# Two projection stages of a graph-attention kernel: store rings of 6 and 10 buffers, loops written out, stores and row counts in another order

## The chip, the cores and the metric

One core of one Trainium2 chip runs the whole program. The metric is the device time of one execution in microseconds. Before the change it is 6261.07 us, the median of three runs (6257.98 to 6265.99).

## The reference

`x` holds 6250 nodes of 256 features, and 200,000 edges (`src`, `dst`, sorted by `dst`) join them. With `xn = layernorm(x)`:

```python
x = x + gnn(xn, src, dst) + mix(xn[None])[0]      # gnn: two graph-attention layers
x = x + ffn(layernorm(x)[None])[0]                # ffn: 8 experts, weighted by a softmax of the mean row

def gat_layer(x, W, a_l, a_r, b, src, dst, n):    # called twice by gnn: 2 heads of 128, then 1 of 256
    z = (x @ W).reshape(n, heads, d)
    el, er = einsum('nhd,hd->nh', z, a_l), einsum('nhd,hd->nh', z, a_r)
    e = leaky_relu(el[src] + er[dst], 0.2)
    alpha = segment_softmax(e, dst)
    return segment_sum(z[src] * alpha[:, :, None], dst) + b
```

Between the two layers there is a `relu`. `mix` is an attention with second-order features over all nodes. Only the making of `z` is touched here: once from `xn` (first stage) and once from the hidden row of layer one (second projection).

## The kernel before

The program is a row of stages with a barrier between them: a first stage, the softmax over edges of layer one, the gathers of layer one, the second projection, the softmax and the gathers of layer two, and the experts. A stage starts when every engine has finished the one before it.

Nodes lie in NT = 50 tiles of 128 rows. `X` is the whole input in on-chip memory (6.4 MB), `acc` the accumulator that holds it; `ztab` and `xtab` are tables in device memory, 50 tiles of 128 KB each.

**First stage (`first_stage`, L159 to L581).** Two things run side by side.

The projection handles the 50 tiles in order. For tile j, ScalarE normalises it into `xs` (L541), TensorE transposes it (`turn`, L479), ScalarE copies the transpose to `xT` (L546), TensorE multiplies by `wz` (`project`, L487), and ScalarE copies out 4 terms to `elr` (L550) and 256 columns to `zs` (L553). SyncE stores `zs` to `ztab` (L315). `xs`, `xT` and `zs` have two buffers each, so z_out of tile j waits for the store of tile j-2 (L552). The loops run in pairs of tiles with a register as the index; a helper `gated` puts a semaphore wait against a register and a semaphore increment of its own before an instruction. ScalarE does tiles 0 to 7, then the root of tiles 10 to 49 (`roots(2, ...)`, L523), which ends with a wait for VectorE's `shifts(2, ...)` (L338, L339). It then issues two small transfers (`neighbours`, L528) and goes on with tiles 8 to 19. Then come three stores (`index_rows`) and tiles 20 to 49, and last eight copies of transposed weights (L581). TensorE does tiles 0 to 19, then 26 transposes of edge rows into `e_pp` (L504), which need VectorE to empty `e_pp` (L426), and then the other tiles.

The edge work sits on GpSimd and VectorE. GpSimd issues 26 indirect gathers (`e_dx`, `e_dstf`, L265), then 50 more in five groups of ten (L270). The groups alternate between two buffers (`ex` and `r_g`), so group 2 waits until VectorE has counted group 0 (`s_u`, L269), group 3 until it has counted group 1, and group 4 until it has counted group 2. VectorE, in order: statistics of `X`, a wait for the 26 gathers (L407), index arithmetic (L408 to L421) with `shifts(2)` inside it, copies out of `e_pp` (L426), the comparisons `same`, `starts`, `chain` (L429 to L432), small biases (L435 to L439), the five group counts (L445, L446, four instructions for each), `first_edge` (L448 to L453), and last `ends` (L455 to L457). Only the counts free the gather buffers.

SyncE issues its transfers strictly in the order of its program: loads, three zero fills of 832 KB (`er`, L291, L294), weights, a small table `block_of` that is stored and, after a wait for that store, loaded back (L304 to L306), all of `X` to `xtab` in one transfer of 6.4 MB (L309), one tile to `qtab` (L310), and only then the 50 stores of z (L315).

**Second projection (`second_projection`, L1474 to L1591).** VectorE makes the hidden tile in three instructions (`hidden`, L1518 twice, L1522), TensorE transposes (L1547), ScalarE copies (L1573), TensorE multiplies (L1554), ScalarE copies z to `z_zs` (L1578), and VectorE then copies the terms (`terms`, L1526). The orders of the engines are fixed: VectorE does hidden(j+2), terms(j); TensorE turn(j+1), project(j); ScalarE transposed(j+1), z_out(j). Again two buffers, loops over pairs with registers, and `gated`.

Of the kernel before, what the change touches and what calls it, by code (L numbers as in the profile page):

```python
# [12 lines left out]
P = 128  # L13
# [23 lines left out]
UNITS = (STEPS + UA - 1) // UA  # L37
SLOTS = 4
# [122 lines left out]
def first_stage(nc, sb, pb, sem, gated, ident, iota, acc, st, elr, ztab, qtab, xtab, mix, keep, D, T, bias, x, src, dst, W1, al1, ar1, b1, b2,  # L161
# [3 lines left out]
    with ctx:  # L165
# [10 lines left out]
        xs, xT, zs = t("xs", [P, 2, C]), t("xT", [P, 2, 2, P]), t("zs", [P, 2, C])  # L176
# [24 lines left out]
        J = T["ends"][:, 0:NG * P].rearrange("p (k e) -> p k e", e=P)  # L201
# [18 lines left out]
        s_zd = [sem(f"p_z_stored{u}") for u in range(2)]  # L220
# [3 lines left out]
        with nc.Block() as block:  # L224
# [49 lines left out]
            def _(sp):  # L274
# [15 lines left out]
                sp.wait_ge(s_zero, 1)  # L290
                sp.dma_start(D["er1"].rearrange("(p c) h -> p (c h)", c=COLS), zero[:, :]).then_inc(s_ez, 16)  # L291
                for h in range(2):
                    half = D["er2"][h * P * COLS // 2:(h + 1) * P * COLS // 2, :]
                    sp.dma_start(half.rearrange("(p c) h -> p (c h)", c=COLS // 2), zero[:, :]).then_inc(s_ez, 16)  # L294
# [12 lines left out]
                for n in range(parts):  # L307
                    sp.wait_ge(s_x[n], 32 if n == parts - 1 else 16)
# [9 lines left out]
                sp.wait_ge(s_x0, 32)  # L318
                for u in range(2):
                    sp.wait_ge(s_zd[u], PAIRS * 16)  # L320

            @block.vector
            def _(dve):
# [109 lines left out]

                dve.wait_ge(s_bias, 5 * 16)
# [6 lines left out]
                for g in range(NT // NG):  # L441
                    cut = slice(g * NG, g * NG + NG)
                    dve.wait_ge(s_gr[g % 2], 16 * NG * (g // 2 + 1))
                    for op, to in ((ALU.is_lt, less), (ALU.is_equal, equal)):
                        ch.link(dve.tensor_tensor(J, GR[g % 2][:, :, :], bcast(T["node"][:, cut], P), op))  # L445
                        ch.link(dve.tensor_reduce(to[:, cut], J, AX_X, ALU.add))  # L446
                    dve.sem_inc(s_u, 1)
# [7 lines left out]
                ch.link(dve.tensor_tensor(T["ends"][:, :], dx[:, 2:2 + COLS], dx[:, 1:1 + COLS], ALU.not_equal))  # L455
                ch.link(dve.tensor_scalar(T["ends"][:, :], T["ends"][:, :], -BIG, None, ALU.mult))
                ch.link(dve.tensor_reduce(T["chain"][:, 1:2], T["ends"][:, :], AX_X, ALU.add))  # L457
# [3 lines left out]
            def _(pe):  # L461
                pe.wait_ge(s_id, 4)
                pe.sem_inc(s_t, 2)
                pe.sem_inc(s_elr, 2)
                pe.sem_inc(s_zc, 2)
# [24 lines left out]
                def pairs(first, last_):  # L490
                    with pe.Fori(first, last_) as i:
                        for u in range(2):
                            turn(i * 2 + (u + 1), 1 - u)
                            project(i * 2 + u, u)
# [24 lines left out]
            def _(act):  # L519
# [19 lines left out]
                def normalised(j, u):  # L539
                    gated(act, "act", s_t, j + 1)  # L540
                    act.activation(xs[:, u, :], X[:, bass.ds(j, 1), :].rearrange("p a c -> p (a c)"), ACT.Identity,  # L541
                                   scale=rs[:, bass.ds(j, 1)], bias=shift[:, bass.ds(j, 1)]).then_inc(s_xs, 1)

                def transposed(j, u):
                    act.wait_ge(s_t, j + 3)
                    act.copy(xT[:, u, :, :], pT[u][:, :, :]).then_inc(s_xt, 1)  # L546

                def z_out(j, pair, u):
                    act.wait_ge(s_z, j + 1)
                    act.copy(elr[:, bass.ds(j, 1), :].rearrange("p a c -> p (a c)"), pZ[u][:, C:C + 4]).then_inc(s_elr, 1)  # L550
                    if pair is not None:
                        act.wait_ge(s_zd[u], pair * 16)  # L552
                    act.copy(zs[:, u, :], pZ[u][:, 0:C]).then_inc(s_zc, 1)  # L553

                normalised(0, 0)
                normalised(1, 1)
# [1367 lines left out]
```

## Time and profile before

| what | value |
|---|---|
| time of the profiled execution | 6261.69 us |
| its span, first to last instruction | 6260.0 us |
| median of the three runs | 6261.07 us |
| first stage | 0 to 184.8 us of the span |
| second projection | about 2651 to 2762 us |
| PE / DVE / ACT / POOL busy over the span | 81% / 58% / 44% / 53% |

The busy shares are averages over stages with different limits, so they say little of a stage of 185 us. Times in the views are us from the start of the span; PE is TensorE, DVE is VectorE, ACT is ScalarE, POOL is GpSimd and SP is SyncE. The stages are in a row, so time taken from one of them is taken from the whole unless a later one changes as well.

### The profile page before, as it was taken

What the parts mean: (1) busy time and instruction counts of PE and PEld (TensorE: products, weight loads), DVE (VectorE), ACT (ScalarE), POOL (GpSimd) and SP (SyncE); (2) the same over time, 40 slices, a digit from 0 to 9 for tenths busy, and PEclk for the clock granted to TensorE, in tenths of its full rate; (3) what the DMA queues carried; (4) which work ended last, traced back from release to release, by engine and by line L of the source; (5) the groups of instructions that cost most, each with busy time, mean ns of one, the idle gap of its engine ahead of it and who ended that gap; (6) DMA issues with size and microseconds to landing.
All of it is one profiled execution on the core that took longest, in us unless ns stands there. A gap on an engine that the chain in (4) does not pass through costs nothing. (4 is left out here: it accounts for less than half of the span.)

```text
span 6260.0 us, 140135 instructions
## 1 busy us (share of the span) xinstructions
PE 5067.6 (81%) x33230; PEld 3614.6 (58%) x33230; DVE 3659.9 (58%) x7385; ACT 2773.9 (44%) x6841; POOL 3297.1 (53%) x3539
## 2 busy tenths in 40 slices
PE   5794777887877788769588888888888859999999
PEld 3693443444433444348466666656666638888888
DVE  5787777767677666658665556666565552222222
ACT  4001455555555555420355555555555523333333
POOL 5401777777777777620477777777777720000000
PEclk9896999999999999989799999999999969999999
DMA  6551333333333333348233333333333340000000
GB/s 214 142 181 60 110 110 110 110 109 111 111 110 111 111 110 109 98 106 280 80 115 114 114 114 114 115 114 114 114 115 114 114 118 6 6 5 7 5 7 6
DMA packets 292027, 627.86 MB, mean 100 GB/s; under 512 B 80837, under 2 KB 159427, under 8 KB 291848
## 3 DMA queue, kind: packets, MB, share of 16 engines
q0 software_dynamic: 160832, 428.90, 23.9%
q1 hardware_dynamic: 116820, 195.26, 9.5%
q10 hardware_dynamic: 14328, 3.14, 0.7%
q8 instruction: 21, 0.34, 0.0%
q14 instruction: 26, 0.21, 0.0%
HBM read 582.16 MB, written 44.88 MB: 100 GB/s over the span
## 5 line engine op out<-in xcount | busy, mean ns | idle before, releaser
L891 POOL DMA_INDIRECT g_row<-ztab,g_idx x1616 | 1544.1, 955 | 488.1 <-issue 432.5
L891 POOL DMA_INDIRECT w_row<-ztab,w_idx x1616 | 1532.5, 948 | 486.5 <-issue 427.1
L1351 PE MATMUL w_ps<-w_scaled,w_onehot 128*128 128x257 f32 x3232 | 1123.5, 439 | 355.7 <-ACT w_scaled L1283 244.1
L979 ACT ACTIVATE g_scaled<-g_row,ex 128x128 f32<-128x128 f32 x3232 | 1081.0, 393 | 643.1 <-DMA g_row<-ztab,g_idx 607.5
L1025 PE MATMUL g_ps<-g_scaled,g_onehot 128*128 128x258 f32 x3232 | 1017.6, 427 | 224.5 <-ACT g_scaled L979 103.0
L1283 ACT ACTIVATE w_scaled<-w_row,ex 128x256 f32<-128x256 f32 x1616 | 812.2, 508 | 870.1 <-DMA w_row<-ztab,w_idx 865.5
L1427 DVE TENSOR_TENSOR acc<-acc,w_ps 128x257 f32 x1616 | 681.5, 422 | 763.7 <-PE w_ps L1351 682.3
L1025 PEld LDWEIGHTS g_ps<-g_scaled,g_onehot 128*128 128x128 f32 x3232 | 591.5, 203 | 798.0 <-ACT g_scaled L979 466.7
L1118 DVE TENSOR_TENSOR acc<-acc,g_ps 128x258 f32 x1616 | 683.0, 423 | 565.1 <-PE g_ps L1025 378.8
L1351 PEld LDWEIGHTS w_ps<-w_scaled,w_onehot 128*128 128x128 f32 x3232 | 530.3, 202 | 679.4 <-ACT w_scaled L1283 539.5
L1722 DVE SCALAR_TENSOR_TENSOR acc<-f_pY,f_wt,acc 128x256 f32 (+1 forms) x400 | 175.2, 479 | 842.8 <-PE f_pY L1857 842.8
L1785 ACT ACTIVATE f_h<-f_pH,f_add,f_mul 128x256 f32<-128x256 f32 x800 | 408.5, 561 | 560.5 <-PE f_pH L1836 560.5
L1035 PE MATMUL g_pK<-g_KF,g_vpad 128*33 128x512 f32 (+2 forms) x800 | 458.6, 658 | 206.5 <-DVE g_KF L158 204.2
L1338 PEld LDWEIGHTS w_qY<-KVS,w_QT 128*128 128x128 f32 x3136 | 397.4, 191 | 25.8 <-ACT w_QT L1303 13.1
L1338 PE MATMUL w_qY<-KVS,w_QT 128*128 128x33 f32 x3136 | 385.5, 267 | 0.0
L1836 PE MATMUL f_pH<-f_h,f_w 128*128 128x256 f32 x1600 | 381.8, 381 | 0.5
L1836 PE MATMUL f_pH<-f_xT,f_w 128*128 128x256 f32 x1600 | 379.9, 380 | 0.9 <-ACT f_xT L1791 0.9
L1857 PE MATMUL f_pY<-f_wo,f_h 128*128 128x256 f32 x1600 | 380.5, 381 | 0.0
L1836 PEld LDWEIGHTS f_pH<-f_xT,f_w 128*128 128x128 f32 x1600 | 304.9, 191 | 42.9 <-issue 1.3
L1857 PEld LDWEIGHTS f_pY<-f_wo,f_h 128*128 128x128 f32 x1600 | 300.0, 190 | 47.1 <-issue 8.3
L1836 PEld LDWEIGHTS f_pH<-f_h,f_w 128*128 128x128 f32 x1600 | 300.1, 190 | 45.5 <-issue 6.7
L1324 PE MATMUL w_qT<-ident,w_QF 128*128 128x128 f32 x1764 | 284.5, 287 | 9.9 <-DVE w_QF L158 9.7
(432 smaller groups left out, 6365.8 us busy)
## 6 DMA issues: line engine op xcount, KB each, us to landing
l_loa<-src_lo_d SPq DMA_DIRECT2D x101, 512.0 KB
l_lob<-src_lo_d SPq DMA_DIRECT2D x101, 512.0 KB
g_row<-ztab,g_idx POOLq DMA_INDIRECT x1616
w_row<-ztab,w_idx POOLq DMA_INDIRECT x1616
xtab<-acc SPq DMA_DIRECT2D x1, 6400.0 KB, 22.3
ztab<-zs SPq DMA_DIRECT2D x50, 128.0 KB
g_x<-xtab SPq DMA_DIRECT2D x50, 128.0 KB
ztab<-z_zs SPq DMA_DIRECT2D x50, 128.0 KB
```

The lines of the kernel that those rows point to most:

```text
L891: pool.indirect_dma_start(G[n][:, :], None, ztab, bass.IndirectOffsetOnAxis(ap=idx[:, slot, first + n:first + n + 1], axis=0)).then_inc(s_ ...
L979: ins = act.activation(GS[:, m, h * w:h * w + w], G[m][:, h * w:h * w + w], ACT.Copy, scale=T["ex"][:, bass.ds(at + n, 1), h])
L1025: pe.matmul(ps[n % NB][:, :], OH[:, m, :], GS[:, m, :], start=True, stop=True).then_inc(s_mm, 1)
L1035: pe.matmul(pK[h % BANKS][0:rows, :], values, KF[:, h % KEPT * MAIN:(h % KEPT + 1) * MAIN], start=False, stop=False, skip_group_check=True ...
L1118: dve.tensor_tensor(to, to, ps[n % NB][:, :], ALU.add).then_inc(s_add, 1)
L1283: act.activation(GS[:, m, 0:C], G[m][:, :], ACT.Copy, scale=T["ex"][:, bass.ds(at + n, 1), 0]).then_inc(s_gs, 1)
L1338: mm = pe.matmul(flat[:, h * V1:(h + nh) * V1], QT[:, g % 3, c % 4, :], rhs, start=False, stop=c == CH - 1, skip_group_check=True)
L1351: pe.matmul(ps[n % NB][:, :], OH[:, m, :], GS[:, m, :], start=True, stop=True).then_inc(s_mm, 1)
L1427: dve.tensor_tensor(to, to, ps[n % NB][:, :], ALU.add).then_inc(s_add, 1)
L1785: ins = act.activation(h[:, e % 2, c, :], p[e % 2][:, c, :], ACT.Relu, bias=add[:, layer, k:k + 1], scale=mul[:, layer, k:k + 1])
L1836: mm = pe.matmul(p[e % 2][:, m, :], w[:, e, c, m * P:m * P + P], h_of(c), start=c == 0, stop=c == 1)
L1857: mm = pe.matmul(pY[e % 2][:, u, :], h2[:, e % 2, c, u * P:u * P + P], wo[:, e, c, :], start=c == 0, stop=c == 1)
```

## The change

- **Rings of store buffers.** The first stage gets ZS = 6 buffers for `zs` (two of its own, four in `mix["KVS"]`, which is free in this stage) with six semaphores; the second projection gets Z2 = 10. z_out of tile j waits for the store of tile j-6 or j-10.
- **Loops written out.** The loops over pairs on SP, ACT, PE and DVE in both stages become Python loops: constant addresses, waits on constants, no `gated`, no loop branches. The initial increments of the semaphores go, and tiles 0 and 1 have no wait in their place.
- **Order of SP's transfers.** The three zero fills leave their place ahead of the weights and go behind z stores 3, 7 and 11. The one store to `xtab` becomes five of 1.28 MB, behind z stores 19, 25, 31, 37 and 43; `qtab` goes behind the last. The z stores thus start right after `block_of`.
- **Row counts on VectorE.** The count of group 0 moves ahead of the copies out of `e_pp`; the count of group 1 moves behind `chain[0]`, followed by `ends` and `chain[1]`; groups 2 to 4 stay behind the biases. Groups 0 and 1 use `T["ends"]` as scratch, the others the front of `ex`.

```diff
-        xs, xT, zs = t("xs", [P, 2, C]), t("xT", [P, 2, 2, P]), t("zs", [P, 2, C])
+        spare = mix["KVS"][:, :, :].rearrange("p q e -> p (q e)")
+        z_near = t("zs", [P, 2, C])
+        zs = [z_near[:, n, :] for n in range(2)] + [spare[:, n * C:(n + 1) * C] for n in range(ZS - 2)]
-        J = T["ends"][:, 0:NG * P].rearrange("p (k e) -> p k e", e=P)
+        J = [one[:, 0:NG * P].rearrange("p (k e) -> p k e", e=P) for one in (T["ends"], both)]
...
-                sp.wait_ge(s_zero, 1)
-                sp.dma_start(D["er1"].rearrange("(p c) h -> p (c h)", c=COLS), zero[:, :]).then_inc(s_ez, 16)
...
-                sp.dma_start(xtab[0:NT * P, :].rearrange("(k p) c -> p k c", p=P), X[:, :, :]).then_inc(s_x0, 16)
-                sp.dma_start(qtab[TOK * P:(TOK + 1) * P, :], X[:, NT - 1, :]).then_inc(s_x0, 16)
-                with sp.Fori(0, PAIRS) as i:
-                    for u in range(2):
-                        sp.wait_ge(s_zc, i * 2 + (u + 3))
-                        sp.dma_start(ztab[bass.ds(i * (2 * P) + u * P, P), :], zs[:, u, :]).then_inc(s_zd[u], 16)
+                for j in range(NT):
+                    sp.wait_ge(s_zc, j + 1)
+                    sp.dma_start(ztab[j * P:(j + 1) * P, :], zs[j % ZS]).then_inc(s_zd[j % ZS], 16)
+                    if j == 3:
+                        sp.wait_ge(s_zero, 1)
+                        sp.dma_start(D["er1"].rearrange("(p c) h -> p (c h)", c=COLS), zero[:, :]).then_inc(s_ez, 16)
+                    if j in (7, 11):
+                        h = (j - 7) // 4
+                        half = D["er2"][h * P * COLS // 2:(h + 1) * P * COLS // 2, :]
+                        sp.dma_start(half.rearrange("(p c) h -> p (c h)", c=COLS // 2), zero[:, :]).then_inc(s_ez, 16)
+                    if j in range(19, 19 + 6 * parts, 6):
+                        n = (j - 19) // 6
+                        sp.wait_ge(s_x[n], 32 if n == parts - 1 else 16)
+                        sp.dma_start(xtab[n * K * P:(n + 1) * K * P, :].rearrange("(k p) c -> p k c", p=P), X[:, n * K:(n + 1) * K, :]).then_inc(s_x0, 16)
...
+                def count(g, J):
+                    cut = slice(g * NG, g * NG + NG)
+                    dve.wait_ge(s_gr[g % 2], 16 * NG * (g // 2 + 1))
+                    for op, to in ((ALU.is_lt, less), (ALU.is_equal, equal)):
+                        ch.link(dve.tensor_tensor(J, GR[g % 2][:, :, :], bcast(T["node"][:, cut], P), op))
+                        ch.link(dve.tensor_reduce(to[:, cut], J, AX_X, ALU.add))
+                    dve.sem_inc(s_u, 1)
+
+                count(0, J[0])
                 for k in range(JS):
...
+                count(1, J[0])
+                ch.link(dve.tensor_tensor(T["ends"][:, :], dx[:, 2:2 + COLS], dx[:, 1:1 + COLS], ALU.not_equal))
...
-                for g in range(NT // NG):
+                for g in range(2, NT // NG):
+                    count(g, J[1])
...
                 def project(j, u):
                     pe.wait_ge(s_xt, j + 1)
-                    gated(pe, "pe", s_elr, j + 1)
-                    gated(pe, "pe", s_zc, j + 1)
+                    if j >= 2:
+                        pe.wait_ge(s_elr, j - 1)
+                        pe.wait_ge(s_zc, j - 1)
...
+                def z_out(j):
+                    act.wait_ge(s_z, j + 1)
+                    act.copy(elr[:, j, :], pZ[j % 2][:, C:C + 4]).then_inc(s_elr, 1)
+                    if j >= ZS:
+                        act.wait_ge(s_zd[j % ZS], j // ZS * 16)
+                    act.copy(zs[j % ZS], pZ[j % 2][:, 0:C]).then_inc(s_zc, 1)
...
@@ second_projection @@
-                hidden(0, 0)
-                hidden(1, 1)
-                with dve.Fori(0, PAIRS - 1) as i:
-                    for u in range(2):
-                        hidden(i * 2 + (2 + u), u)
-                        terms(i * 2 + u, u)
+                hidden(0)
+                hidden(1)
+                for j in range(NT - 2):
+                    hidden(j + 2)
+                    terms(j)
```

The other loops over pairs change in the same way.

## Rows read from the trace of the kernel before

**Rows 1.** Timeline of ACT, first stage: start us, duration us, what, idle before and releaser.
```profile
75.51 0.37 ACT L553 COPY zs<-p_Z 128x256 f32<-128x256 f32 x1 [25.25 <-DMA ztab<-zs]
...
87.20 0.37 ACT L546 COPY xT<-p_T 128x256 f32<-128x256 f32 x1 [2.91 <-issue]
...
117.23 0.37 ACT L553 COPY zs<-p_Z 128x256 f32<-128x256 f32 x1 [0.89 <-DMA ztab<-zs]
...
163.14 0.37 ACT L581 COPY wproj<-p_w 128x256 f32<-128x256 f32 x1 [0.78 <-PE p_w L515]
```

**Rows 2.** Timeline of DVE, first stage.
```profile
76.22 1.89 DVE L408 TENSOR_TENSOR ex<-e_dx,first_node 128x1664 f32<-128x1664 f32 x1 [12.69 <-DMA e_dstf<-src_f,tile_of]
...
84.40 0.40 DVE L338 RECIPROCAL rs<-root 128x40 f32<-128x40 f32 x1 [1.24 <-ACT root L523]
...
106.57 0.60 DVE L426 CAST src_of<-e_pp 128x256 int32<-128x256 f32 x1 [17.17 <-PE e_pp L504]
...
117.28 1.89 DVE L432 TENSOR_REDUCE chain<-starts 128x1 f32<-128x1664 f32 x1
...
119.81 1.49 DVE L445 TENSOR_TENSOR ends<-ex,node 128x1280 f32<-128x1280 f32 x1
...
170.38 1.49 DVE L445 TENSOR_TENSOR ends<-ex,node 128x1280 f32<-128x1280 f32 x1 [9.40 <-DMA ex<-dst_f,row_tile]
...
177.55 0.19 DVE L453 CAST first_edge<-e_pos 128x50 int32<-128x50 f32 x1
...
180.76 1.89 DVE L457 TENSOR_REDUCE chain<-ends 128x1 f32<-128x1664 f32 x1
```

**Rows 3.** Timeline of POOL, first stage: gathers at a group's first or last issue.
```profile
71.31 0.94 POOL L265 DMA_INDIRECT e_dstf<-src_f,tile_of  x1 [0.30 <-issue]
...
101.46 0.95 POOL L270 DMA_INDIRECT r_g<-dst_f,row_tile  x1 [0.30 <-issue]
126.20 2.13 POOL L270 DMA_INDIRECT ex<-dst_f,row_tile  x1 [23.80 <-DVEq L447]
...
139.16 0.94 POOL L270 DMA_INDIRECT ex<-dst_f,row_tile  x1 [0.30 <-issue]
...
166.82 0.95 POOL L270 DMA_INDIRECT ex<-dst_f,row_tile  x1 [0.30 <-issue]
```

**Rows 4.** Timeline of SP's queue, first stage: start us, time until issued.
```profile
52.51 16.61 SPq L310 DMA_DIRECT2D qtab<-acc  x1
69.50 86.93 SPq L315 DMA_DIRECT2D ztab<-zs  x50
```

**Rows 5.** The page's DMA issues: KB of one, us from issue to landing.
```profile
xtab<-acc SPq DMA_DIRECT2D x1, 6400.0 KB, 22.3
```

**Rows 6.** Busy us of each engine in one stretch: PE, PEld, DVE, ACT, POOL, clock, DMA, GB/s.
```profile
130.00:140.00 10.00, 9.82 (x42) 6.14 (x42) 2.04 (x2) 8.99 (x28) 7.87 (x8) 1.00 0.46 144
```

**Rows 7.** Timeline of DVE, second projection.
```profile
2662.51 0.61 DVE L1518 SCALAR_TENSOR_TENSOR z_xs<-acc,small,gat_bias 128x128 f32<-128x128 f32 x2
...
2703.80 0.61 DVE L1518 SCALAR_TENSOR_TENSOR z_xs<-acc,small,gat_bias 128x128 f32<-128x128 f32 x2 [0.69 <-issue]
...
2705.03 0.61 DVE L1518 SCALAR_TENSOR_TENSOR z_xs<-acc,small,gat_bias 128x128 f32<-128x128 f32 x2 [0.20 <-issue]
...
2706.78 0.16 DVE L1526 TENSOR_SCALAR elr<-z_pZ 128x2 f32 x1 [0.81 <-ACT z_zs L1578]
2707.63 0.61 DVE L1518 SCALAR_TENSOR_TENSOR z_xs<-acc,small,gat_bias 128x128 f32<-128x128 f32 x2 [0.69 <-issue]
```

**Rows 8.** Timeline of PE and of ACT, second projection, in the same round.
```profile
2705.08 1.04 PE L1554 MATMUL z_pZ<-z_w,z_xT 128*128 128x258 f32 x4
...
2706.26 0.37 ACT L1578 COPY z_zs<-z_pZ 128x256 f32<-128x256 f32 x1 [0.61 <-PE z_pZ L1554]
```

**Rows 9.** Timeline of DVE and PEld in the softmax of layer two, its first rounds.
```profile
2789.06 0.99 DVE L732 TENSOR_REDUCE l_valb<-l_b1b 128x800 f32 x1 [1.18 <-issue]
...
2793.67 0.10 PEld L676 LDWEIGHTS l_b1b<-l_pushb,l_farb 128*128 128x128 bf16 x1 [1.73 <-issue]
```

More of the change, by code:

```diff
@@ L37 @@
 UNITS = (STEPS + UA - 1) // UA
+ZS = 6
 SLOTS = 4
@@ L219, in first_stage @@
                                     "normalised", "T", "xT", "z", "z_copied", "elr", "const", "x_stored", "bias")]
-        s_zd = [sem(f"p_z_stored{u}") for u in range(2)]
+        s_zd = [sem(f"p_z_stored{u}") for u in range(ZS)]
         rows = E // COLS
@@ L289, in _ @@
                     sp.dma_start(a.rearrange("(p c) -> p c", c=COLS), b[:, :]).then_inc(s_dw, 16)
[L290 to L294 removed]
+                sp.wait_ge(s_zero, 2)
                 sp.dma_start(D["ones"].rearrange("(p c) -> p c", p=P), ones_b[:, 0:SLOTS * UA]).then_inc(s_dz, 16)
@@ L490, in pairs @@
                 def pairs(first, last_):
[L491 to L494, printed above, removed]
+                    for j in range(2 * first, 2 * last_):
+                        turn(j + 1, (j + 1) % 2)
+                        project(j, j % 2)
                 turn(0, 0)
@@ L537, in _ @@
                 roots(1, 0, K)
[L539 to L546, printed above, removed]
@@ L548, in z_out @@
-                def z_out(j, pair, u):
-                    act.wait_ge(s_z, j + 1)
[L550 to L556, printed above, removed]
-                transposed(0, 0)
-                for u in range(2):
-                    transposed(u + 1, 1 - u)
-                    normalised(u + 2, u)
-                    z_out(u, None, u)
@@ L562, in pairs, with normalised @@
-                def pairs(first, last_):
-                    with act.Fori(first, last_) as i:
-                        for u in range(2):
-                            transposed(i * 2 + (u + 1), 1 - u)
-                            normalised(i * 2 + (u + 2), u)
-                            z_out(i * 2 + u, i, u)
-                pairs(1, K // 2 - 1)
+                def normalised(j):
+                    if j >= 2:
+                        act.wait_ge(s_t, j - 1)
+                    act.activation(xs[:, j % 2, :], X[:, j, :], ACT.Identity, scale=rs[:, j:j + 1], bias=shift[:, j:j + 1]).then_inc(s_xs, 1)
@@ L570, in _ @@
+                normalised(0)
+                normalised(1)
+                transposed(0)
+                def pairs(first, last_):
+                    for j in range(2 * first, 2 * last_):
+                        transposed(j + 1)
+                        normalised(j + 2)
+                        z_out(j)
+                pairs(0, K // 2 - 1)
                 roots(2, K, NT)
@@ L1487, in second_projection @@
         s_h = sem("z_hidden")
-        s_zd = [sem(f"z_stored{u}") for u in range(2)]
+        s_zd = [sem(f"z_stored{u}") for u in range(Z2)]
         with nc.Block() as block:
@@ L1494, in _ @@
                 sp.dma_start(avec[:, 1, :], ar2.rearrange("h d -> (h d)").partition_broadcast(P)).then_inc(s_w, 16)
-                with sp.Fori(0, PAIRS) as i:
-                    for u in range(2):
-                        sp.wait_ge(s_zc, i * 2 + (u + 1))
-                        sp.dma_start(ztab[bass.ds(i * (2 * P) + u * P, P), :], zs[:, u, :]).then_inc(s_zd[u], 16)
-                for u in range(2):
-                    sp.wait_ge(s_zd[u], 16 + PAIRS * 16)
+                for j in range(NT):
+                    sp.wait_ge(s_zc, j + 1)
+                    sp.dma_start(ztab[j * P:(j + 1) * P, :], zs[:, j % Z2, :]).then_inc(s_zd[j % Z2], 16)
+                for u in range(Z2):
+                    sp.wait_ge(s_zd[u], NT // Z2 * 16)
             @block.vector
@@ L1551, in project @@
                     pe.wait_ge(s_xt, j + 1)
-                    gated(pe, "pe", s_e, j + 1)
+                    if j >= 2:
+                        pe.wait_ge(s_e, j - 1)
                     for c in range(2):
@@ L1557, in _ @@
                 turn(0, 0)
-                with pe.Fori(0, PAIRS - 1) as i:
-                    for u in range(2):
-                        turn(i * 2 + (u + 1), 1 - u)
-                        project(i * 2 + u, u)
+                for j in range(NT - 2):
+                    turn(j + 1, (j + 1) % 2)
+                    project(j, j % 2)
                 turn(NT - 1, 1)
```

89 lines of the change are left out of this document (40 added, 49 removed).

## The prediction

> **What bounds the kernel now.** I began with the page's slices only to find where the two stages lie, since its chain of waits ends in the experts and says nothing of them. Then I read each engine's timeline through the first stage, to see which one is last, and what it waited for. The reader is to see that the long waits there are links of one chain over four engines.
>
> VectorE ends the stage. Its last instruction, `chain` from `ends`, runs from 180.76 to 182.65 [rows 2]; ScalarE has been done since 163.51 [rows 1]. Backwards from that end: the last count begins at 170.38, when the last ten gathers have landed [rows 2]; GpSimd has issued gathers almost without a pause since 126.20 [rows 3]; and it began then because it had waited 23.80 us for VectorE's first count [rows 3]. That count began at 119.81 [rows 2], far too late, for its gathers had been issued by about 90 (the ten of group 1 after them end at 102.41 [rows 3], at 1.25 us each). It was late because VectorE stood in its fixed order before the copies out of `e_pp`, idle 17.17 us until 106.57 [rows 2]. TensorE makes `e_pp` behind tile 19, and the tiles were late through ScalarE. ScalarE waited 25.25 us for a z store until 75.51 [rows 1]: SyncE took 16.61 us to get rid of the issue behind the 6.4 MB store and reached the first z store at 69.50 [rows 4].
>
> The second wait matters as much. ScalarE restarts tile 8 at 87.20 [rows 1], behind VectorE's shifts, which stand behind the landing of 26 gathers at 76.22 and come at 84.40, then idle for 1.24 us only, for ScalarE's root [rows 2].
>
> In the second projection no engine is full. VectorE repeats a round of two tiles, from 2703.80 to 2707.63, 3.83 us, with 0.69 us of "issue" at the loop's end and 0.20 in its middle [rows 7].
>
> **Part 1: ring of 6 and the new order on SyncE.** The 25.25 us wait goes, but nearly all of it turns up again. With free buffers ScalarE finishes tiles 0 to 7 at about 60 instead of 84 and then waits for the shifts. These follow the landing of the 26 gathers. The last is issued by 72.25 [rows 3] and landed at 76.22, 3.97 us later, while `xtab` was being stored. With that store gone from this stretch I take the 2.6 us of the last group (issued by 167.77 [rows 3], seen at 170.38 [rows 2]): landing at 74.85, gain 1.4 us. Bounds: 0 (nothing gained) and 3.97 (no latency at all). The root is then done in advance, so the 1.24 us go too. ScalarE restarts 2.6 us earlier. What is late next is the gather chain on GpSimd, not a store.
>
> From 87.20 to about 106.3 it does 12 tiles; TensorE is at 9.82 of 10 us in the steady part, with 28 ScalarE instructions, which is seven tiles, so 1.43 us a tile [rows 6]. Written out, the waits against registers go. TensorE is nearly full, so I give this only 0.05 us a tile (bounds 0 and the 0.20 us of "issue" of a loop's middle, [rows 7]): 0.5 us for tiles 8 to 19. `e_pp` is there 3.1 us earlier, at 103.5 for 106.57.
>
> The moved stores themselves: three fills of 832 KB and five stores of 1.28 MB now lie between z stores. The 6.4 MB took 22.3 us [rows 5], so a fifth takes about 4.5 us and a fill about 3. Six buffers cover 6 x 1.43 = 8.6 us, so I cost them at nothing; without that cover each of the five would hold ScalarE for up to 4.5 us. The fills land before VectorE asks for them (the third goes at tile 11, near 92, and is asked for near 109).
>
> **Part 2: counts moved up.** Count 0 is four instructions of 1.49 us [rows 2] with small gaps, 6.1 us. It runs from about 92 to 98, in the idle time of 17.17 us before `e_pp` [rows 2], and costs nothing; if the gathers were 5 us later it would begin to push the `e_pp` copies. GpSimd does group 2 directly behind group 1, from about 103 to 118, in what was its 23.80 us wait. Now the chain, in marks of the trace:
>
> - `chain[0]` ended at 117.28 + 1.89 = 119.17 [rows 2]; 3.1 earlier is 116.1.
> - Count 1 follows: + 6.1 = 122.2. GpSimd starts group 3 0.3 later, 122.5.
> - A group took from 126.20 to 140.10, 13.9 us, with VectorE working beside it [rows 3]. Groups 3 and 4: 2 x 13.9 + 0.3 = 28.1, to 150.6. Count 2, freeing the buffer for group 4, comes behind `ends` (182.65 - 177.74 = 4.9 us), biases (0.6) and 6.1, at 133.8, 2.6 us before it is needed at 136.4; so the moved `ends` costs nothing, but has only that cover.
> - Landing 2.6, to 153.2. Last count and `first_edge` took from 170.38 to 177.74, 7.4 us [rows 2]: end at 160.6. `ends` is no longer behind it.
>
> End of VectorE 160.6 for 182.65: gain 22. Check of the other engines: ScalarE ended at 163.51 [rows 1]; less 3.1, less the 0.89 us store wait [rows 1], less 30 tiles x 0.05, it ends at 158.0, 2.6 us ahead of VectorE. So the two are close, and a ScalarE that doesn't speed up would still not be much behind. SyncE's last z store would be issued near 151 and land before 160. Bounds of this part: 18 us (landing as before, no gain in the tile, a group at 14.5 with the last wait exposed) to 26 (landing early, groups at 12.5 us, that is 10 x 1.25).
>
> **Part 3: second projection written out.** The round of two tiles is a closed chain: hidden(j+1) at 2703.80, 0.94 us of VectorE, its transpose, project(j) at 2705.08 to 2706.12, copy of z from 2706.26 [rows 8], terms(j) at 2706.78 [rows 7], and then hidden(j+3). Without the 0.69 it is 3.14 us. The 0.69 is loop branch, registers and `gated`. In straight code hidden(1) followed hidden(0) with no idle time at all [rows 7]. I take a gap of 0.05 behind terms, the value nearest to that row (bounds: 0 and the 0.20 of a loop's middle). Per round 0.64 us; 24 rounds, less one in which TensorE is still at the low clock: 15 us (bounds 11 and 17). The next limit is far: VectorE needs 2 x 1.15 us of the 3.2, TensorE 2 x 1.25. The ring of 10 brings nothing here: the trace has one store wait, of 0.7 us at the end.
>
> **Part 4: more code.** Nothing in the trace prices this directly. The softmax of layer two, whose loop bodies are long, shows idle "issue" of 1.18 us on VectorE and 1.73 on TensorE in its first rounds [rows 9], where nothing but the arrival of instructions is left as a cause. The written-out loops are some 400 to 750 instructions for ScalarE, TensorE and VectorE each, about 2700 in all. The Trainium skill, "Advanced Engine Details and Errata", section "ISA Cache", speaks against the change here: a cache line holds 256 instructions, and there are two lines. By that there would be some ten more lines to bring; whether straight code waits for them is not shown by any row.
> I take ten stalls as the count that the number of instructions suggests when they come in blocks like those of [rows 9]. Bounds: 0 (all fetched ahead) and 10 x 1.73 = 17 us. Much of it would lie in idle time, so I take 2 us.
>
> **Sum.** 22 + 15 - 2 = 35 us. Against the profiled execution's own time, 6261.69 (span 6260.0 and 1.69 around it): 6226.7. That execution is 0.6 over the median of the runs, so 6226.
>
> **Rivals.**
> - *Code stalls exposed.* Ten stalls at 1.2 to 1.7 us on the chain instead of 2 us in all: 37 - 14 = 23, so 6238. For it: [rows 9]. Against: most of VectorE's first stage is straight code already and shows no such idle time. The Trainium skill's section above stands behind this one.
> - *Second projection keeps its round.* If the 0.69 is not the loop but time that terms needs to hand on, part 3 gives 2 us only: 6239. Against: the middle of the same body has 0.20.
> - *Counts do not shorten the gather chain.* VectorE's work beside GpSimd slows each issue (2.13 for 0.94 at 126.20 [rows 3]); if all of groups 2 to 4 ran at 2.13 + 0.30 = 2.4 us an issue, groups 3 and 4 would take 48 us for 28, and the first stage would gain 2: 6246.
> - *Slower.* Instructions come over the same DMA engines as the data, which are busy in the first stage. If each of ten blocks waited behind data, the whole gain of 37 us is used up at 3.7 us a block; at 5 us a block the time is 6261.7 - 37 + 50 = 6275. For it: SyncE's 16.61 us [rows 4] show what a full queue does. Against: after the change no transfer of over 1.3 MB is left in the stage behind the loads.
>
> **How the numbers follow.** Forecast 6226: 0.74, its own range 6218 to 6234. Code stalls exposed 0.10, second projection unchanged 0.08, gather chain unchanged 0.05, slower 0.02, and 0.01 for that a ring wait or the like makes no difference at all. 0.2% (12.5 us) is about what a measurement of this kernel can tell from no change. All cases but the last two, and part of the third rival, are faster than 6248.6: faster 0.95, same 0.03, slower 0.02. The range of 8 in 10 is 6216 to 6240: the forecast's own, both first rivals, and early landings below.
>
> **What would show each step.** ScalarE's 25.25 us wait replaced by one of about 22 us that ends near 84 and is put to VectorE's shifts; `e_pp` copies at 103 to 104; GpSimd with no gap between groups 1 and 2, and a gap of some 4 us before group 3 that ends near 122; VectorE's last instruction the one of `first_edge`, near 160.6; rounds of 3.2 us for 3.83 in the second projection, ending 15 us sooner; all later stages as long as before. The prediction is wrong if "issue" idle times over 1 us appear in the written-out code, if the shifts come later than 84, if ScalarE waits for z stores behind an `xtab` part, or if the first stage ends on ScalarE.

## The result and the profile after

| | before | after |
|---|---|---|
| median of the runs | 6261.38 us (6257.98 to 6265.99, 4 runs) | 6210.97 us (6208.74 to 6213.63, 4 runs) |
| ratio, 95% interval | | 0.9919 [0.9902, 0.9936] |
| profiled execution, span | 6261.69, 6260.0 | 6208.74, 6206.9 |
| mark "next stage fills its table" (end of the first stage) | 184.8 | 162.3 |
| second projection, first `z_xs` to the fill that follows | 100.8 | 77.1 |
| experts' normalisation setup (from `d_x` to `f_pY`) | 70.8 | 71.8 |

The forecast was 6226, with a range of 6216 to 6240. The change saved 50.4 us where 35 were forecast, so the time fell below the range: the forecast was wrong, on the side of too small a gain.

First the first stage of the kernel after. Timeline of VectorE (start us, duration us, engine, line, operation, idle before and releaser):

```profile
73.75 1.90 DVE L415 TENSOR_TENSOR ex<-e_dx,first_node 128x1664 f32<-128x1664 f32 x1 [10.25 <-DMA e_dstf<-src_f,tile_of]
...
80.73 0.40 DVE L345 RECIPROCAL rs<-root 128x40 f32<-128x40 f32 x1
81.17 0.20 DVE L346 SCALAR_TENSOR_TENSOR shift<-mean,rs 128x40 f32<-128x40 f32 x1
...
90.23 1.56 DVE L434 TENSOR_TENSOR ends<-ex,node 128x1280 f32<-128x1280 f32 x1 [4.53 <-DMA ex<-dst_f,row_tile]
...
101.15 0.60 DVE L443 CAST src_of<-e_pp 128x256 int32<-128x256 f32 x1 [4.79 <-PE e_pp L515]
...
113.79 1.49 DVE L434 TENSOR_TENSOR ends<-r_g,node 128x1280 f32<-128x1280 f32 x1
...
152.72 1.49 DVE L434 TENSOR_TENSOR ex<-ex,node 128x1280 f32<-128x1280 f32 x1 [6.46 <-DMA ex<-dst_f,row_tile]
...
159.89 0.19 DVE L470 CAST first_edge<-e_pos 128x50 int32<-128x50 f32 x1
162.29 3.47 DVE L702 MEMSET l_fara<- 128x4096 uint32 x1 [2.20 <-PEq L84]
```

They answer to [rows 2]: the shifts start at 73.75 for 76.22, the reciprocal waits for no root, the 17.17 us of idle time ahead of `e_pp` are down to 4.79 with the first count in them, and the last instruction is the one of `first_edge`, at 159.89 for a VectorE end of 182.65. ScalarE, against [rows 1]:

```profile
81.46 1.21 ACTq L539 DMA_DIRECT2D e_dx<-e_dx  x1
82.69 0.61 ACTq L540 DMA_DIRECT2D e_dx<-e_dx  x1
83.35 0.37 ACT L557 COPY xT<-p_T 128x256 f32<-128x256 f32 x1 [19.52 <-issue]
...
154.76 0.37 ACT L588 COPY wproj<-p_w 128x256 f32<-128x256 f32 x1 [0.78 <-PE p_w L526]
```

The 25.25 us wait for a z store is gone. What stands in its place is a wait of 19.52 us. Tiles 0 to 7 were done by 56, the root by 63.83, and then ScalarE waits for the shifts: VectorE ends them at 81.37, ScalarE issues its two small transfers from 81.46 to 83.30 and goes on at 83.35. The row of the copy says "issue"; what it waited for is read from these times and from the order of the code. POOL, against [rows 3], has no gap between the groups now and one of 2.83 us ahead of group 3, where 23.80 stood:

```profile
102.20 0.94 POOL L274 DMA_INDIRECT ex<-dst_f,row_tile  x1 [0.30 <-issue]
...
120.17 2.89 POOL L274 DMA_INDIRECT r_g<-dst_f,row_tile  x1 [2.83 <-DVEq L436]
...
148.37 0.94 POOL L274 DMA_INDIRECT ex<-dst_f,row_tile  x1 [0.30 <-issue]
```

The second projection, timelines of VectorE, then TensorE, then ScalarE, one round of two tiles, to be laid beside [rows 7, 8]:

```profile
2641.62 0.16 DVE L1535 TENSOR_SCALAR elr<-z_pZ 128x2 f32<-128x2 f32 x1 [0.84 <-ACT z_zs L1581]
2641.70 0.60 DVE L1528 SCALAR_TENSOR_TENSOR z_xs<-acc,small,gat_bias 128x128 f32<-128x128 f32 x2
...
2644.45 0.16 DVE L1535 TENSOR_SCALAR elr<-z_pZ 128x2 f32<-128x2 f32 x1 [0.72 <-ACT z_zs L1581]
...
2642.97 1.04 PE L1560 MATMUL z_pZ<-z_w,z_xT 128*128 128x258 f32 x4
...
2644.04 0.37 ACT L1581 COPY z_zs<-z_pZ 128x256 f32<-128x256 f32 x1 [0.50 <-PE z_pZ L1560]
```

The round is 2644.45 - 2641.62 = 2.83 us (2.82 over many rounds) for 3.83. A leg is the time from one hand-off between engines to the next. Cut at the same four marks, hidden, project, copy of z, terms, the round reads:

| leg of the round | before [rows 7, 8] | after |
|---|---|---|
| hidden starts to project starts | 1.28 | 1.27 |
| project starts to copy of z starts | 1.18 | 1.07 |
| copy of z starts to terms starts | 0.52 | 0.41 |
| terms starts to next hidden starts | 0.85 | 0.08 |
| sum | 3.83 | 2.83 |

22.5 us of the gain lie in the first stage and 23.7 in the second projection. That is 46.2 of the 50.4 between the medians; the other 4.2 (6.9 between the two traces, whose spans differ by 53.1) lie in stages whose code the change doesn't touch. The two gather stages (2036.1 and 2018.8 us in the kernel after) took 2029 to 2043 and 2018 to 2023 in the profiled executions of the kernels below, all with the same code there. A few us of difference between two single traces are therefore no evidence of a gain by the change.

### The profile page after: what moved, and what is told of

It is laid out like the page before. It is cut to its first block and busy times, and to the rows that moved or that the text cites. A ratio compares the mean times of both kernels' runs of the same rounds, so it can differ in the third digit from the quotient of the medians.

```text
span 6206.9 us, 138544 instructions
## 1 busy us (share of the span) xinstructions
PE 5057.7 (81%) x33230; PEld 3610.4 (58%) x33230; DVE 3657.9 (59%) x7385; ACT 2784.0 (45%) x6841; POOL 3299.6 (53%) x3539
## 5 line engine op out<-in xcount | busy, mean ns | idle before, releaser
L986 ACT ACTIVATE g_scaled<-g_row,ex 128x128 f32<-128x128 f32 x3232 | 1094.1, 393 | 713.7 <-DMA g_row<-ztab,g_idx 684.8
```

The lines of the kernel that those rows point to most:

```text
L986: ins = act.activation(GS[:, m, h * w:h * w + w], G[m][:, h * w:h * w + w], ACT.Copy, scale=T["ex"][:, bass.ds(at + n, 1), h])
```

## The experiments

All ratios are to runs of the kernel before on the same chip. "Kernel after" means the one of the change.

**The kernel after once more**

> The kernel after the change, once more, in five rounds. Theory A (the gain is the first stage's 22.5 us and the second projection's 23.7): ratio 0.9926, 46 us under before; the later stages differ from the first trace by single us in either direction, the two gather stages by up to 4. Theory B (some 7 us more in the later stages): 53 us under before, and the stages behind each projection as short as in the first trace of after.

Measured 6214.72 us (6210.43 to 6217.82), ratio 0.9924 [0.9910, 0.9937]. The first stage ends at 163.2, the second projection takes 77.6 us. The stage gains of 21.6 and 23.2 us repeat; what lies above their sum does not repeat to the us (48.3 us in all, for 50.4).

**Each half alone**

First stage as after, second projection as before (`second_projection` taken whole from the kernel before):

> The first stage as after the change, the second projection as before it (two buffers, loops over pairs). Theory A (the gain is made in the two stages alone; the other stages differ only as executions differ): the second projection takes 23.7 us more than after the change, with rounds of 3.83 us, so 6211 + 24 = 6235, and 22.5 us under the kernel before. Theory B (some 7 us of the gain lie in the later stages, because the two written-out loops move the code behind them): 6235 to 6242, with softmax and gathers of layer two as long as before the change. Rival to both: the second projection saved only the 15 us that I predicted, the rest is elsewhere: 6226.

Measured 6254.04 (6250.09 to 6259.93, 11 runs), ratio 0.9984 [0.9975, 0.9993]. The first stage does end at 163.0 and the second projection takes 100.9, so 22 us should be left; only 11 are. The missing 11 us are in neither part of the change. They lie in a loop 5000 us later, which takes the experts' statistics (below).

Second projection as after, first stage as before:

> The first stage as before the change, the second projection as after it. Theory A: first stage ends at 184.8 us as before, second projection with rounds of 2.8 us: 6211 + 22.5 = 6233.5, 27 under before at most. Theory B: the gathers of layer one, 3 us shorter after the change, are as long as before it again, those behind the second projection stay short: up to 6237. Together with the run of the other half, the two gains must add up to 50 us if the halves are independent.

Measured 6241.82 (6230.87 to 6251.66, 5 runs), ratio 0.9965 [0.9951, 0.9978]: 21.9 us by the ratio (14 to 31 by its interval), for 23.7 in the stage's own length (77.1 us, first stage 184.2). The second projection keeps its gain by itself.

**The first stage taken apart**

Ring of 6 and the new order on SyncE, counts where they were:

```diff
-                count(0, J[0])
...
-                count(1, J[0])
...
-                for g in range(2, NT // NG):
-                    count(g, J[1])
+                for g in range(NT // NG):
+                    count(g, J[0])
```

> After the change, but all five row counts and the ends behind the biases as before; rings, written-out loops and store order stay. Theory A (the order of the counts is most of the first stage's gain): gathers of group 2 wait for the first count until about 120.8, three groups of 13.9 follow, VectorE ends near 177 for 160.1: 17 us slower, 6228. Rival (the earlier e_pp copies made most of it): at most 6 us slower, 6217.

Measured 6234.40 (5 runs), ratio 0.9951 [0.9937, 0.9964]. The first stage ends at 179.2, 5.6 us sooner than before.

Only the counts and `ends` moved up in the kernel before, all else as before:

> The kernel before with the order of the row counts alone changed (group 0 ahead of the e_pp copies, group 1 and the ends behind the first chain). Theory A: count 1 ends near 125.3, two groups of gathers to 154, VectorE ends near 165, ScalarE at 163.5 as before: 17 to 18 us faster than before, 6243. Rival: it needs the early z stores as well, since ScalarE's 25 us wait sets the time of e_pp: under 6 us faster, 6255 to 6261.

Measured 6259.97 (11 runs), ratio 0.9988 [0.9979, 0.9997]. The first stage ends at 167.9, 16.9 us sooner, and again some 12 us are lost in the experts' statistics. The two edits of the stage add up: 5.6 + 16.9 = 22.5, as much as both together. The 5.6 us are those of the ring, the written-out loops and the order of stores together.

**The ring of 6 in the first stage**

```diff
-ZS = 6
+ZS = 2
```

> The kernel after with a ring of 2 instead of 6 store buffers in the first stage, order of the queue and counts as after. Three fills and five stores of a fifth of x now stand between z stores with a cover of two tiles (2.8 us). By my prediction an uncovered fifth holds ScalarE for up to 4.5 us, a fill for up to 3: e_pp copies some 2 to 5 us later than 101.2, ScalarE's end 155.1 plus 8 to 20 us, and the stage then ends on ScalarE at 163 to 172 instead of 162.3 with the next stage's fill: total 6213 to 6226. Rival, the order alone does it and the queue passes a z store beside the big ones without a wait: nothing changes, 162 to 163, total 6210 to 6216, no waits on z stores in ScalarE's rows.

Measured 6220.07 (6217.94 to 6224.85), ratio 0.9945 [0.9932, 0.9959]. Three views of its trace: ScalarE's waits in the first stage (engine, line, waited for: us in total, times, longest), VectorE's timeline, ScalarE's last copy:

```profile
ACT zs L564 <- DMA ztab<-zs: 16.5, 9, 4.2
...
103.82 0.60 DVE L443 CAST src_of<-e_pp 128x256 int32<-128x256 f32 x1 [7.24 <-PE e_pp L515]
...
161.68 0.19 DVE L470 CAST first_edge<-e_pos 128x50 int32<-128x50 f32 x1
177.66 3.47 DVE L702 MEMSET l_fara<- 128x4096 uint32 x1 [15.79 <-PEq L84]
...
175.34 0.37 ACT L588 COPY wproj<-p_w 128x256 f32<-128x256 f32 x1 [0.78 <-PE p_w L526]
```

Six buffers give a store the time of six tiles before its buffer is needed again; this time is its cover. With two buffers ScalarE waits nine times, 16.5 us in all, and ends at 175.7 for 155.1, later than VectorE at 161.9; the next stage waits 15.79 us at its entry where the kernel after waited 2.20. The stage ends at 177.7, beyond the 163 to 172 that I expected. `e_pp` moved by 2.7 us only. A store of 1.28 MB took 5.7 us from issue to landing here and in the kernel after. So four spare buffers carry 15 us of the first stage's end: with a ring of two the bound moves from VectorE to ScalarE, and 7 of the 22.5 us are left.

**The round of the second projection taken apart**

The old loops and ring of two, but without the semaphore increment behind each guarded wait:

```diff
-                    gated(dve, "dve", s_t, j + 1)
+                    dve.wait_ge(s_t, j + 1)
...
-                    gated(pe, "pe", s_e, j + 1)
+                    pe.wait_ge(s_e, j + 1)
...
-                    gated(act, "act", s_zd[u], pair * 16 + 16)
+                    act.wait_ge(s_zd[u], pair * 16 + 16)
```

> First stage as in the kernel after. Second projection: the loops over pairs of tiles and the ring of two of the kernel before, but without the semaphore increment that the kernel before issues behind each guarded wait (one per tile on VectorE, TensorE and ScalarE). Kernel after: 77.1 us for this stage, kernel before 100.7. The question is what makes up the 1.01 us a round that the change saved where 0.64 were forecast. Theory A, the loops themselves (branch, register values, waits against registers): the stage stays at 97 to 101 us and the round at 3.7 to 3.83, total about 6232 to 6238. Theory B, the increments behind the waits, which each cost a step of the hand-off between engines: the stage comes to 84 to 92 us, total 6220 to 6230. The experts' statistics loop keeps its fast turn by its place in VectorE's program (1367, like 1369 before), so 22 to 25 us there; if it is slow, 11 us more.

Measured 6227.49 (6223.61 to 6235.09), ratio 0.9956 [0.9943, 0.9970]; stage 95.9 us. Timeline of VectorE:

```profile
2664.89 0.16 DVE L1536 TENSOR_SCALAR elr<-z_pZ 128x2 f32 x1
2665.15 0.62 DVE L1528 SCALAR_TENSOR_TENSOR z_xs<-acc,small,gat_bias 128x128 f32<-128x128 f32 x2
...
2666.90 0.16 DVE L1536 TENSOR_SCALAR elr<-z_pZ 128x2 f32 x1 [0.80 <-ACT z_zs L1588]
2667.64 0.61 DVE L1528 SCALAR_TENSOR_TENSOR z_xs<-acc,small,gat_bias 128x128 f32<-128x128 f32 x2 [0.58 <-issue]
...
2668.50 0.16 DVE L1536 TENSOR_SCALAR elr<-z_pZ 128x2 f32 x1
```

Straight code as after, but with the increments put back:

```diff
-                        dve.wait_ge(s_t, j - 1)
+                        gated(dve, "dve", s_t, j - 1)
...
```

(the same for `s_e` on TensorE and `s_zd` on ScalarE)

> The kernel after, with the semaphore increments of the kernel before put back behind the guarded waits of the second projection, straight code otherwise. Theory A (loops): the stage stays at 77 to 80 us, total 6211 to 6218. Theory B (increments): 85 to 93 us, round 3.1 to 3.5 us, total 6220 to 6230. If both theories hold a part, this run and the one before it add up to the 23.6 us.

Measured 6211.54 (6205.03 to 6219.97), ratio 0.9929 [0.9915, 0.9942]; stage 80.6 us, round 2.98 us:

```profile
2666.76 0.16 DVE L1535 TENSOR_SCALAR elr<-z_pZ 128x2 f32<-128x2 f32 x1 [0.72 <-ACT z_zs L1581]
2666.88 0.61 DVE L1528 SCALAR_TENSOR_TENSOR z_xs<-acc,small,gat_bias 128x128 f32<-128x128 f32 x2
...
2669.74 0.16 DVE L1535 TENSOR_SCALAR elr<-z_pZ 128x2 f32<-128x2 f32 x1 [0.72 <-ACT z_zs L1581]
```

| kernel | round | stage |
|---|---|---|
| before: loops and increments | 3.83 | 100.8 |
| loops without increments | 3.61 | 95.9 |
| straight code with increments | 2.98 | 80.6 |
| after: straight code | 2.82 | 77.1 |

The loops cost 0.79 us a round (3.61 - 2.82) or 18.8 us; the increments 0.22 in the loops and 0.16 in straight code, 4.9 or 3.5 us. Neither stage length fell into a range given for it, and the total times fell one into each theory's range; both theories hold a part, the loops four fifths of it. The two savings, 4.9 and 20.2 us, add up to 25.1 for 23.7, since an increment costs more inside a loop. The two kernels with loops also have the ring of two, and the next run puts up to 1.6 of the 18.8 us on that. The leg from project to the copy of z goes with the increments (1.18 in both kernels that have them, in the last trace from 2668.15 to 2669.33; 1.07 to 1.08 in the two without). The one from the copy to terms goes with the loops, 0.52 in both that have them, 0.41 in both that don't.

**The ring of 10**

```diff
-Z2 = 10
+Z2 = 2
```

> The kernel after with a ring of 2 instead of 10 store buffers in the second projection, loops written out. By my prediction the ring of 10 brings nothing: a store of 128 KB is issued with the copy of z and has to land within the 2.82 us of a round, and landed in about 2 us. Forecast: stage 77 to 79 us, total 6211 to 6217. Rival, the ring is what shortened the round further than forecast: round back to 3.1 to 3.2 us, stage 84 to 86 us, ScalarE rows with waits on the z store, total 6219 to 6223.

Measured 6210.30 (6206.71 to 6225.31), ratio 0.9925 [0.9912, 0.9939]; stage 78.7 us. The trace is of its longest execution, 6225.31. ScalarE's waits in the stage:

```profile
ACT z_zs L1581 <- DMA ztab<-z_zs: 2.6, 2, 1.6
```

Two store waits of 2.6 us together, and a round of 2.82 us otherwise (terms start at 2671.24 and 2674.06). Written out, two buffers cost 1.6 us of the stage in this trace, and nothing that the whole kernel's time can tell.

**One small instruction more**

Two kernels had lost 11 to 12 us in a loop that no edit had touched. In that loop VectorE takes statistics of 50 tiles, one `bn_stats` a turn. To see whether the loop's place in the program does it, one fill of a single column of a buffer that nobody reads any more was put at the end of VectorE's part of the second projection of the kernel before:

```diff
                 terms(NT - 1, 1)
+                dve.memset(prod[:, 0:1], 0.0)
```

> The kernel before with one more VectorE instruction at the end of the second projection, a memset of 128x1 that nobody reads (0.1 us). Theory C (a short loop far behind gets slower with its place in VectorE's program: the statistics of the experts took 0.71 us a turn instead of 0.49 in both kernels that had 1370 instructions ahead of it, 0.49 in those with 1369, 1533 and 1534): this kernel has 1370 ahead of it, so the 50 turns take 35.4 us for 23.0 and the kernel is 11 to 12 us slower than before. Rival (the two slow loops came from the change of the row counts or of the projection, not from their place): no difference, ratio 1.000.

Measured 6278.05 (6270.97 to 6281.10, 11 runs), ratio 1.0023 [1.0014, 1.0032]: 15 us slower (9 to 20 by the interval), 12 of them in the statistics loop. VectorE in the statistics loop, the kernel before:

```profile
5099.16 23.03 DVE L137 BATCH_NORM_STATS2 f_stats<-acc  x50 [1.25 <-PEq L83]
5122.34 0.25 DVE L143 TENSOR_TENSOR f_rs<-f_stats 128x50 f32<-128x50 f32 x1
```

and with the one fill added, the timeline and the loop's own row of the instruction groups (busy us, mean ns, idle before and its releasers):

```profile
5097.79 0.43 DVE L137 BATCH_NORM_STATS2 f_stats<-acc  x1 [1.25 <-PEq L83]
5098.84 0.43 DVE L137 BATCH_NORM_STATS2 f_stats<-acc  x1 [0.61 <-issue]
5099.54 0.43 DVE L137 BATCH_NORM_STATS2 f_stats<-acc  x1 [0.28 <-issue]
...
5132.79 0.43 DVE L137 BATCH_NORM_STATS2 f_stats<-acc  x1 [0.28 <-issue]
...
L137 DVE BATCH_NORM_STATS2 f_stats<-acc x50 | 21.3, 427 | 15.3 <-issue 14.1 <-PEq L83 1.2
```

The instruction itself takes 427 ns in both. With the added fill each turn has 0.28 us of "issue" behind it, 14.1 us over the loop, and the loop takes 35 us for 23. The same slow form stands in the kernels with the second projection of before and with the counts alone, both with the loop at place 1370 of VectorE's program (its `bn_stats` is the 1370th instruction, waits and branches counted), as here. At 1367, 1369, 1533, 1534 and 1582 it is fast (eight kernels, the two of the change among them). One instruction more, to 1371:

```diff
                 terms(NT - 1, 1)
+                dve.memset(prod[:, 0:1], 0.0)
```

in the kernel whose second projection is the old one:

> The first stage as after the change, the second projection as before it, and one more VectorE instruction (a memset of 128x1) at its end: 1371 instead of 1370 instructions ahead of the statistics loop of the experts. Theory C with a boundary passed within one place: the loop is fast again, 22.5 us under before, ratio 0.9964. Theory C with a wider zone: still slow, 11 us under before, ratio 0.9982. Rival: as the zone does not exist, ratio 0.9984 as without the memset.

Measured 6253.13, ratio 0.9984 [0.9975, 0.9993], loop 35.6 us: still slow. So the place decides: it alone, moved by an instruction of 0.06 us, made the loop slow as forecast.

The traces also show what is special about these places. The program reaches the engines as packets on two queues that the page calls "instruction", q8 and q14. In all four slow kernels a packet of 8 KB comes on q14 1.1 us after the loop's start (at 5098.94 with the added fill). The kernel before has no packet there, but one at 5125.42, 3.2 us behind the loop's end (both kernels have one more, 2.9 us after the loop's start). At place 1367 it comes 2.3 us behind the end, and the loops of the other six fast kernels have none in them or within 10 us. The slow loop thus seems to lie across a seam between two pieces of the program. But nothing is fetched again in each turn: with the fill no packet of program comes between 5101 and 5133, while the turns go on at 0.71 us, and the kernels with and without the fill moved the same 21 and 26 packets over the whole span. A packet doesn't say which engine it is for, so the seam is inferred from its time; why each turn then costs 0.28 us more stays open.

**An attempt at a faster kernel**

Count 1 directly behind the copies of `e_pp`, and the 50 statistics written out without a loop:

```diff
+                count(1, J[0])
...
-                count(1, J[0])
...
-                tile_statistics(dve, X, st, 0, NT, s_st)
+                for k in range(NT):
+                    dve.bn_stats(st[:, k, :], X[:, k, :]).then_inc(s_st, 1)
```

> The kernel after the change with two more edits: the count of group 1 stands right behind the e_pp copies instead of behind the first chain, and the statistics of the experts (50 turns of a loop of one instruction) are written out. By the trace of after: GpSimd's wait of 2.83 us ahead of group 3 goes, so VectorE ends the first stage near 157.3 for 160.1; the statistics take 50 x 0.43 = 21.5 us for 24.5. Together 5.8 us under after. Rival for the first: ScalarE (155.1) or a slower issue of the gathers takes it back; rival for the second: the 0.49 us a turn is the instruction's own time, not the loop's, and nothing goes.

Measured 6214.78 (6208.24 to 6217.72), ratio 0.9922 [0.9908, 0.9935]: no better than the kernel after. VectorE's timeline, then the last weight loads on SP's queue (start us, time until issued):

```profile
5050.55 11.84 DVE L138 BATCH_NORM_STATS2 f_stats<-acc 128x6 f32<-128x256 f32 x36 [0.95 <-PEq L84]
...
5066.99 0.25 DVE L150 TENSOR_TENSOR f_rs<-f_stats 128x50 f32<-128x50 f32 x1
...
5077.55 0.86 DVE L1721 TENSOR_SCALAR f_xs<-acc,f_mean,f_rs 128x256 f32<-128x256 f32 x2 [5.15 <-DVEq L1765]
...
5065.28 5.66 SPq L1682 DMA_DIRECT2D f_wo<-in_L_ffn_Wo_dram  x8
```

The statistics took 16.4 us for 24.5, less than the 21.5 that I expected, since each now starts before the one ahead has ended. Then `f_xs` waits 5.15 us where the kernel after waited 0.38. In the code it stands behind a wait for 27 weight loads, which the releaser in the row doesn't name; the last of these was issued by 5070.94, 6.6 us before the wait ended. Counted from the first issue of the stage's loads, the last is issued 20.4 us later here and 20.9 us later in the kernel after, so the weights come hardly sooner. That this is the wait is read from the code and these times, not tested. The 8 us gained ahead of it are worth 3.7 (68.1 us for the setup, 71.8 in the kernel after). The earlier count 1 let GpSimd start group 3 without its gap, at 117.25 for 120.17, but groups 3 and 4 took 29.6 us for 29.1, and the stage ended at 160.8, 1.5 us sooner. These 5.2 us of the two stages don't show in the kernel's time: its interval is 8 us wide to either side, and in this trace the gathers of layer two, whose code is the same, took 4 us more than in the kernel after.

## Why the prediction was wrong

*Part 1, ring of 6 and SyncE's order: right in its mechanism, too small.* The long wait did turn up again as one for the shifts, and nothing of the xtab stores or fills showed in ScalarE's rows. The 26 gathers were seen to have landed at 73.75 (forecast 74.85), ScalarE restarted at 83.35 (84.6), and the 12 tiles took 17.8 us where 19.4 stood before, 0.13 us a tile for the forecast's 0.05. `e_pp` came at 101.15 (103.5), 5.4 us sooner instead of 3.1. The kernel with a ring of two shows that my statement on the cover was right too: without it single waits reached 4.2 us (forecast up to 4.5). The length of a piece was not: I took a fifth of 22.3 us, 4.5, and the profile's page has 5.7 from issue to landing, still within the 8.6 us that six buffers cover.

*Part 2, counts moved up: right.* VectorE's end 160.1 (160.6), gain of the stage 22.5 (22). Inside, three errors cancel: the start 2.3 us sooner, groups 3 and 4 in 29.1 us for 28.1, and the landing 3.4 for 2.6. Count 0 did run in the idle time, from 90.23, and ScalarE ended at 155.1 (158.0). The counts alone brought 16.9 us.

*Part 3, second projection written out: this is the step that failed.* The mechanism was right, the term was mis-sized: 15 us forecast, with bounds of 11 and 17, 23.7 measured. I read one leg of the round, the 0.69 us of "issue" at the loop's end, and left 0.05 behind terms: a saving of 0.64 a round. The leg in fact lost 0.77, since in the kernel after the next hidden starts 0.08 us after terms starts. My sum had put the whole 0.16 us of terms and a gap in series, though the two overlap. And two legs that I had held fixed each fell by 0.11: from project to the copy of z, and from the copy to terms. No "issue" is written on either, because the profile puts the engine's idle time there down to the other engine. I take it that the handling of the register or of the increment is inside that wait, since the one leg shortens in both kernels without increments and the other in both without loops. The runs give the loops 0.79 and the increments 0.16 to 0.22 of the 1.01 us a round (3.83 - 2.82). The rival that the round stays as it is fell by the first trace. That the ring of 10 brings nothing here held for the kernel's time (1.6 us of the stage at most).

*Part 4, more code: the size was wrong, within its bounds.* I charged 2 us. The amount of code was too large to begin with: I had put 400 to 750 more instructions on each of three engines, some 2700 in all, and the built program of after has 415 more for TensorE, 225 for ScalarE, 165 for VectorE (the loop's place went from 1369 to 1534) and 88 for SyncE, 893 in all. In the second projection, which went from 100.8 to 77.1 with all its code written out, the round of after has no idle time put to "issue" on VectorE, TensorE or ScalarE. In the first stage the one long such row of ScalarE is the wait for the shifts, and VectorE has none; TensorE's weight loads have waits of 23.3 and 17.5 us, which stand in the kernel before with 23.1 and 17.7. The page's instruction queues moved 25 and 30 packets (21 and 26 before), so there was more code to bring:

```profile
q8 instruction: 25, 0.41, 0.0%
q14 instruction: 30, 0.25, 0.0%
```

No row of the two stages shows a wait for it. Whether the waits of [rows 9], from which I took the price, are waits for instructions stays open: in the trace of before a packet of program comes at 2791.45, just ahead of TensorE's 1.73 us, but none comes in or just ahead of VectorE's 1.18 us (2787.88 to 2789.06). The Trainium skill, "Runtime: NRT & Kernel Launch", section "Instruction fetch mechanics", says that straight code is streamed and that crossing a block's boundary is mostly hidden; the trace agrees, with no such wait in rounds of 2.82 us. The same section of the Trainium skill says that a taken branch whose target is outside the two blocks at hand has to wait until the target is fetched. The statistics loop at place 1370 pays 0.28 us in each turn, and no packet of program comes over its last 32 us, so what it pays turn by turn is not such a fetch, and there the measurement decides.

*The sum.* Forecast 22 + 15 - 2 = 35. Measured 22.5 + 23.7 + 0 = 46.2 in the stages changed, and some 4 more in executions of unchanged code that vary by as much. Of the miss of 15.4 us, 8.7 are part 3, 2 are part 4, 0.5 are parts 1 and 2 together, and 4.2 lie in the unchanged stages. Part 3 alone brings 6226 down to 6217, which is still in the range; it needed the others too to leave it.

*What I had not priced and should have.* Four kernels of this study, in which VectorE's code is shifted, lost 12 us against the kernel before in a loop far from the edits. The kernel after escaped: its loop went from place 1369 to 1534, both fast. At a slow place its loop would have taken 35.4 us for 24.5, and by this estimate the same change would have been worth 39 or 40 us instead of 50. The only hint of this in the trace of before is the packet of program 3.2 us behind the loop's end.

## What to carry to other kernels

A round that goes over several engines should be cut at every hand-off and each leg compared with the same leg in straight code; the "issue" idle of one engine shows only its own share of what a loop costs, and here it was 0.69 of 1.01 us. Where a big store has to go between small ones, cut it into pieces and size the ring so that it covers one piece: six buffers, 8.6 us, hid pieces of 5.7 us that a ring of two let through, at 15 us of the stage. And after any edit ahead of a short loop, read the loop's time per turn again, even where the edit has nothing to do with it.

## What was not expected of the hardware

A loop of one `bn_stats` a turn on VectorE ran at 0.46 to 0.49 us a turn at five places of the program and at 0.71 at two, with the same 427 ns for the instruction. At the two slow places a packet of program came 1.1 us after the loop's start, and none over its last 32 us. One fill of 0.06 us, placed 2300 us earlier in time, moved it from a fast place to a slow one and made the kernel 15 us slower, ratio 1.0023 [1.0014, 1.0032]. Written out, the same 50 instructions started every 0.33 us and took 0.41 each, so they overlapped.
